# Graph-attention pass: a ring of four gathered groups, two of them in the memory of the node rows

### What does this kernel compute?

```python
h = (x @ W).reshape(N, H, C)                      # x here after the layer norm
a_src = jnp.einsum('nhc,hc->nh', h, att_src)
a_dst = jnp.einsum('nhc,hc->nh', h, att_dst)
e = jax.nn.leaky_relu(a_src[src] + a_dst[dst], negative_slope=0.2)
m = jax.ops.segment_max(e, dst, num_segments=N)
p = jnp.exp(e - m[dst])
denom = jax.ops.segment_sum(p, dst, num_segments=N)
alpha = p / (denom[dst] + 1e-16)
out = jax.ops.segment_sum(alpha[:, :, None] * h[src], dst, num_segments=N)
...
x = x + _L0_gnn_ref(_layernorm(x, axis=-1), edge_index, ...)   # relu(out + bias)
```

### What was edited?

The ring gets four places. Two of them are views of `g.X`, the node rows held on chip, which `gat_sum` doesn't read; their 33 of 49 tiles are overwritten. `gat_finish` loads these 33 tiles again from the input, one transfer behind the load of h in each of its first five steps, and VectorE waits for both. The rings of indices, one-hot matrices and flags, which have the same constant, get a fourth place too.

```diff
-RING = 3
+RING = 4
+HELD = 2
 WROW = D + 2 * HEADS
-assert GROUPS * GB == C and GROUPS % RING == 1
+assert GROUPS * GB == C
+XT = HELD * GB * WROW // D
...
-        rows = sb("rows", [P, RING, GB, WROW])
+        kept_rows = sb("rows", [P, RING - HELD, GB, WROW])
+        held_rows = g.X[:, 0:XT, :].rearrange("p t d -> p (t d)").rearrange("p (z k w) -> p z k w", z=HELD, k=GB)
...
+        def ring(z):
+            z = z % RING
+            return held_rows[:, z] if z < HELD else kept_rows[:, z - HELD]
...
                     from_first(pool, product, (n - RING) * GB + U * (q + 1))
...
-                        pool.indirect_dma_start(rows[:, z, k, :], None, g.gtable,
+                        pool.indirect_dma_start(ring(z)[:, k, :], None, g.gtable,
...
                 sp.dma_start(h[:, i % 2], rows[:, i, :, 0:D]).then_inc(rows_in[i % 2], 16)
+                first, end = G * i, min(G * i + G, XT)
+                if first < end:
+                    sp.dma_start(g.X[:, first:end, :], g.inp["x"][first * P:end * P, :].rearrange("(t p) d -> p t d", p=P)).then_inc(rows_in[i % 2], 16)
...
-                dve.wait_ge(rows_in[i % 2], 16 * (i // 2 + 1))
+                dve.wait_ge(rows_in[i % 2], 16 * sum(1 + (G * j < XT) for j in range(i % 2, i + 1, 2)))
```

More of the change, by code:

```diff
@@ L65 @@
 GROUPS = C // GB
-RING = 3
+RING = 4
+HELD = 2
 WROW = D + 2 * HEADS
-assert GROUPS * GB == C and GROUPS % RING == 1
+assert GROUPS * GB == C
+XT = HELD * GB * WROW // D
+assert XT * D == HELD * GB * WROW and XT <= NT - 1
 def each(engine, body, n):
@@ L820, in gat_sum @@
         zero_ready, zeroed = sems(nc, s, "gs", "zero_ready zeroed")
-        landed = sems(nc, s, "gs", "landed0 landed1 landed2")
-        neg_in = sems(nc, s, "gs", "neg_in0 neg_in1 neg_in2")
+        landed = sems(nc, s, "gs", "landed0 landed1 landed2 landed3")
+        neg_in = sems(nc, s, "gs", "neg_in0 neg_in1 neg_in2 neg_in3")
         sb = lambda n, sh, d=F32: s.enter_context(nc.sbuf_tensor("gs_" + n, sh, d))
-        rows = sb("rows", [P, RING, GB, WROW])
+        kept_rows = sb("rows", [P, RING - HELD, GB, WROW])
+        held_rows = g.X[:, 0:XT, :].rearrange("p t d -> p (t d)").rearrange("p (z k w) -> p z k w", z=HELD, k=GB)
         idx = sb("idx", [P, RING, GB], U32)
@@ L864, in within @@
             return not isinstance(n, int) or lo <= n <= hi
+        def ring(z):
+            z = z % RING
+            return held_rows[:, z] if z < HELD else kept_rows[:, z - HELD]
         def slot_row(z, sl):
-            return rows[:, (z + (sl >= 8)) % RING, (sl + 8) % GB, :]
+            return ring(z - 3 + (sl >= 8))[:, (sl + 8) % GB, :]
         @block.sync
@@ L928, in step @@
                         from_first(act, sc_turned, G1)
-                        act.copy(sc[:, :, :], rows[:, (z - 1) % RING, :, D:D + H1].rearrange("p b h -> p h b")).then_inc(sc_ready, 1)
+                        act.copy(sc[:, :, :], ring(z - 1)[:, :, D:D + H1].rearrange("p b h -> p h b")).then_inc(sc_ready, 1)
                     if sl == 1 and c:
@@ L940, in step @@
                         act.wait_ge(arg_ready, S + 1)
-                        act.activation(rows[:, (z - 2) % RING, :, D:D + HEADS], arg[:, :, :], ACT.Exp).then_inc(exp_ready, 1)
+                        act.activation(ring(z - 2)[:, :, D:D + HEADS], arg[:, :, :], ACT.Exp).then_inc(exp_ready, 1)
                     if sl in (9, 11, 13, 15) and b:
@@ L955, in step @@
                         k0 = (sl + 8) % GB
-                        act.copy(ohf[:, (sl // U) % 2], oh[:, (z + (sl >= 8)) % RING, k0:k0 + U, :]).then_inc(ohf_ready, 1)
+                        act.copy(ohf[:, (sl // U) % 2], oh[:, (z - 3 + (sl >= 8)) % RING, k0:k0 + U, :]).then_inc(ohf_ready, 1)
                     if sl == 8:
@@ L1130, in step @@
                     if sl == 5 and c:
-                        k_arg = lc.mark(dve.tensor_tensor(arg[:, :, :], rows[:, (z - 2) % RING, :, D:D + HEADS], sp8[:, :, 0:HEADS], ALU.add))
+                        k_arg = lc.mark(dve.tensor_tensor(arg[:, :, :], ring(z - 2)[:, :, D:D + HEADS], sp8[:, :, 0:HEADS], ALU.add))
                     if sl == 6 and c:
@@ L1174, in step @@
                             k0 = (sl + 8) % GB
-                            four = rows[:, (z + (sl >= 8)) % RING, k0:k0 + U, :]
+                            four = ring(z - 3 + (sl >= 8))[:, k0:k0 + U, :]
                             part = four[:, :, 0:2 * HD].rearrange("p k (h c) -> p k h c", h=2)
```

### What did one profiled run look like?

How to read it: one execution, slowest core, us unless ns; L and a number is a source line. 1 busy time by engine, 2 the same in 40 slices (tenths; PEclk the granted TensorE clock), 3 DMA queues, 4 the chain that set the end, 5 groups by cost and what they waited for, 6 DMA issues and landing times. The chain is left out here.

```text
span 6026.0 us, 70000 instructions
## 1 busy us (share of the span) xinstructions
PE 4242.6 (70%) x18152; PEld 3136.8 (52%) x18152; DVE 2770.6 (46%) x7322; ACT 1981.1 (33%) x5006; POOL 2287.1 (38%) x2356
## 2 busy tenths in 40 slices
PE   4376776766632049972307999999999997629992
PEld 3244444444422038861105777677777886616651
DVE  2488888878886211114305777533332332610104
ACT  1244444444532013320004666433333332211112
POOL 0366666666647767767772000100010010030004
PEclk8657656666665559986758999999999998769996
DMA  2643434343320137752102333533335332121213
GB/s 86 199 123 109 114 107 114 111 112 109 86 63 0 56 113 210 211 172 80 31 0 72 102 101 99 182 101 101 100 111 169 96 98 70 46 85 56 74 44 92
DMA packets 618026, 603.74 MB, mean 100 GB/s; under 512 B 151544, under 2 KB 541081, under 8 KB 617651
## 3 DMA queue, kind: packets, MB, share of 16 engines
q1 hardware_dynamic: 501064, 333.49, 18.6%
q0 software_dynamic: 110320, 259.57, 14.7%
q10 hardware_dynamic: 6268, 6.40, 0.3%
HBM read 428.62 MB, written 171.37 MB: 100 GB/s over the span
## 5 line engine op out<-in xcount | busy, mean ns | idle before, releaser
L1932 PE MATMUL gl_ps<-hp,gl_wide 128*128 128x512 f32 x7203 | 1735.8, 398 | 300.1 <-ACT gl_wide L1991 293.0
L1932 PEld LDWEIGHTS gl_ps<-hp,gl_wide 128*128 128x128 f32 x7203 | 1345.9, 188 | 633.1 <-ACT gl_wide L1991 297.3
L1024 PE MATMUL gs_ps<-gs_rows,gs_ohf 128*128 128x260 f32 x1760 | 878.7, 626 | 394.2 <-DVE gs_rows L1177 352.7
L911 POOL DMA_INDIRECT gs_rows<-gtable,gs_idx x880 | 918.1, 1043 | 572.6 <-PE gs_ps L1024 294.4
L1991 ACT CAST gl_wide<-gl_adj 128x512 fp32r<-128x512 uint8 (+2 forms) x1274 | 757.4, 596 | 1075.7 <-PE gl_ps L1932 711.6
L1292 POOL DMA_INDIRECT adj<-value,place x832 | 856.1, 1029 | 310.3 <-issue 268.8
L1024 PEld LDWEIGHTS gs_ps<-gs_rows,gs_ohf 128*128 128x128 f32 x1760 | 447.0, 295 | 509.7 <-issue 436.6
L1991 DVE CAST gl_wide<-gl_adj 128x512 fp32r<-128x512 uint8 (+2 forms) x637 | 262.2, 412 | 721.6 <-PE gl_ps L1932 668.9
L1894 POOL DMA_DIRECT2D parts<-gl_parts x98 | 56.9, 581 | 1224.0 <-DVE gl_parts L2071 1213.4
L961 ACT ACTIVATE gs_rows<-gs_rows 128x64 f32<-128x64 f32 x1760 | 488.2, 338 | 0.0
L2037 DVE TENSOR_TENSOR gl_cs<-gl_cs,gl_adj 128x512 f32<-128x512 f32 (+2 forms) x624 | 411.8, 660 | 60.9 <-DMA gl_adj<-adj 5.1
(11 more groups left out here) (379 smaller groups left out, 5209.1 us busy)
## 6 DMA issues: line engine op xcount, KB each, us to landing
gl_adj<-adj SPq DMA_DIRECT2D x1617, 64.0 KB, 1.9
m_w<-in_L_ffn_W SPq DMA_DIRECT2D x114, 512.0 KB, 5.1
adj<-gs_zero SPq DMA_DIRECT2D x49, 784.0 KB, 4.4
parts<-gl_parts POOLq DMA_DIRECT2D x98, 384.0 KB, 3.0
hp<-parts POOLq DMA_DIRECT2D x14, 1792.0 KB, 10.1
gl_own<-parts POOLq DMA_DIRECT2D x147, 128.0 KB, 3.6
n_w<-in_L_ffn_w SPq DMA_DIRECT2D x16, 1024.0 KB, 11.8
slots<-gs_zero SPq DMA_DIRECT2D x3, 4864.0 KB, 19.1
```

Of the source, the lines that this page charges most:

```text
L911: pool.indirect_dma_start(rows[:, z, k, :], None, g.gtable, bass.IndirectOffsetOnAxis(idx[:, z, k:k + 1], 0)).then_inc(landed[z], 16)
L1024: nc.tensor.matmul(ps[:, sl % U, 0:D + HEADS], ohf[:, (sl // U) % 2, sl % U, :], slot_row(z, sl)[:, 0:D + HEADS], start=True, stop=True).t ...
L1932: ins = nc.tensor.matmul(ps[:, bank(n, u), :], wide[:, (NT * n + j) % WR, u * P:(u + 1) * P], hp[:, j, :], start=j == 0, stop=j == NT - 1)
```

### How fast was the old version?

| | |
|---|---|
| time, median of 3 runs | 6032.4 us (6026.71 to 6033.19) |
| profiled execution, its own time | 6027.57 us |
| its span | 6026.0 us |
| first to last gather of the attention pass | 197.8 to 1687.4 us |
| first instruction of `gat_finish` | 1742.9 us |

### What happened to the run time?

Change in run time: -0.21%.

The kernel took 6018.35 us in the median after the change (6015.26 to 6022.56), and 6031.15 us before it in the same comparison: a ratio of 0.9979, 95% interval 0.9970 to 0.9988.

The account below looks back on a forecast made before the run. The prediction took the lockstep of VectorE, ScalarE and TensorE to bound the pass. Its terms, 0 for the pass, 1 us for its start and 0 for the reload, gave 6033 us, between 6023 and 6045.

Parts of the forecast that it names:

- The attention pass: The pass over the groups: expected 0 us, since only one of 55 executions at line 929 waited for a gather.
- a faster end: Gathers delaying the pass without a wait at line 929; given little, with faster by over 0.2% at 0.13.
- GpSimd's waits for TensorE's products: Attention pass, 400 to 1650 us: GpSimd's 232.1 us behind products were waits for places, off the path.
- in lockstep: VectorE, ScalarE and TensorE bound the pass; TensorE's 305.1 us of waiting for VectorE's scaling stays as it is.
- The start of the pass: Start of the attention pass: sixteen more gathers share the DMA engines with zero fills and flags, put at 1 us.
- The reload of the overwritten node rows: Next stage, `gat_finish`: first step begins 2 to 5 us later, hidden behind GpSimd's 25 us to spare, so 0.
- The rival: `gat_finish`: reloads hold up five steps by 8.7 us each, 25 of 43.5 us hidden; slower by over 0.2%: 0.14.

Follow-up runs that it names:

- those with two gathers left out: Kernel with indices copied a group earlier, without the third and fourth gather behind the third wait from the fifth group on: 6030.48 us, 0.9998 of before.

### Why was the prediction wrong?

The forecast was 6033 us, with 6023 to 6045 as its range; the kernel took 6018.35 us, 0.9979 of before.

**The attention pass: the step that failed.** I expected 0 us from it, because ScalarE, the first reader of gathered rows (line 929), waited for a gather once in 55 groups, and I said that a faster end would need "gathers that delay the pass without showing as a wait at line 929; I see none". They do delay it so. The observation held, one wait of 25.9 us before and after, and so did the reading that GpSimd's waits for TensorE's products lay off the path: with only a quarter of the gathers left, released by products, GpSimd stood behind products for 919.0 us (294.4 before), and the kernel took 0.9966 of before. What failed is the conclusion that an engine whose data is never waited for has no effect on the others' time, and with it that VectorE, ScalarE and TensorE, which work through the groups in lockstep, keep their pace. Instead the pass ended 6.3 us earlier in the profiled executions, and VectorE's stop at one register load was 97 ns shorter in the mean of 43 iterations.

**The main cause** is where in VectorE's iteration the gathers run. In every iteration VectorE loads four registers with tile numbers, behind its last instruction on the edge arguments, and stands still until they are there. In the kernel before, that load ended about 0.36 us behind the start of this instruction when the DMA engines carried no zero fill (SyncE fills a DRAM table with zeros, 784 KB in most iterations), 0.96 to 1.04 us with a fill in flight, and 1.09 to 1.28 us when a gather was started just ahead of the fill. With three places the products of the group that lay in a place release its gathers, products are locked to VectorE's work, and a gather stood ahead of the fill, with the long load behind it, in 23 of 43 iterations. With four places ScalarE's copy of the indices releases them, in one burst whose place in the iteration leaves that spot free: no gather stood there, and 1 of 43 loads was long. Shown by runs: four places with the old releases took 0.9996 of before (0.9987 to 1.0005), so the memory and the longer rings give nothing. Four places with the indices copied a group earlier, so that products release the gathers again but the last of a group starts 34.1 us ahead of its reader (29.1 in the changed kernel), took 0.9999 (0.9990 to 1.0008), so the lead gives nothing. That same kernel with three of a group's sixteen gathers moved away from the fill, still released by products and nothing left out, took 0.9976 (0.9965 to 0.9986). The fourth place made the kernel faster by a shift of the gathers' times, not by their lead.

**What stays open.** The load directly accounts for some 6 us (143 ns x 43) of the 12.6 us by which 43 iterations of the kernel with four places and the old releases outlast those of the changed kernel in their traces. Some 5 us more are VectorE's wait for TensorE's transposed scores. TensorE's mean granted clock was 0.787 to 0.791 in the kernels without the gain and 0.795 to 0.801 in those with it (a mean over its two levels, 0.5 and 1.0, that is 1.2 and 2.4 GHz), and no run separated cause from effect there. Nor did a run take the load away by itself; that it is the load through which the gathers act rests on the records. It is 97 to 143 ns longer in the mean in the kernels without the gain (the one before, the old releases, the early indices, and those with two gathers left out) than in the changed one. Outside VectorE's waits no other step differs by more than some 20 ns, but for the last instruction on the edge arguments, which a gather beside it lengthens: with that gather left out the instruction took 0.20 us instead of 0.41, and the kernel still took 0.9998 of before.

**The start of the pass.** I put sixteen more gathers beside the fills at 1 us. The first four groups were read 0.7 to 1.5 us later than before, but the pass's very first gather already started 0.8 us later (198.6 against 197.8 us), and by the eleventh group the two kernels were level. So the number came out about right by luck: at most 0.7 us of it could be the extra gathers', and no run shows that it was.

**The reload of the overwritten node rows.** I expected the first step of the next stage 2 to 5 us late and hidden behind GpSimd, which had 25 us to spare. It waited 3.23 us, and GpSimd still ended the stage, 22.5 us behind VectorE (1842.07 against 1819.57 us). The outcome was right, though the transfers were longer than the 4.7 to 8.7 us that I had taken from the load of h: the reloads landed 7.2 to 12.3 us behind their issue. The rival, five steps held up by a whole transfer each for 6051 us, did not come: only the first step waited.

### What carries over to other kernels?

That a transfer's reader never waits only says that its result isn't late; it doesn't say that the transfer costs nothing while it runs. Look at what the engines in the lockstep load at that moment, here four registers with tile numbers, and at idle time whose named releaser had long ended. A change that shifts when transfers are issued is to be judged by what it shifts them onto, and it may be had without the memory of the change: here moving three gathers behind a later wait, in a kernel with four places, gave the whole gain (whether three places would do was not tried).

### What did the runs show of the hardware?

- VectorE's load of four registers from on-chip memory took longer beside the core's DMA traffic, and VectorE stood still behind it: 0.34 us without a zero fill in flight, 0.94 to 1.0 us in the median with one, 1.17 us with one and a gather started just ahead of it. How the gather acts is not shown: in most of those iterations of the kernel before, its packets began only about 1.6 us behind the start of the last instruction on the edge arguments, when the load had ended. The Trainium skill, page "SBUF — State Buffer", section "SBUF: two separate sides", says that engine ports and DMA ports can't contend with each other. VectorE's arithmetic agrees: between the kernel before and the changed one, no step outside its waits but this load differed by more than 13 ns in the mean, though their gathers run at different times. The register load does not go by it, and there the measurement decides. The page "Runtime: NRT & Kernel Launch" of the Trainium skill, section "Instruction fetch mechanics", puts a register load that the runtime injects at about 200 ns a register. The kernel's own quiet loads went differently: one took 0.34 us for four registers and another 0.32 us for a single one.
- A gather and VectorE instructions beside it went slower together: the last instruction on the edge arguments took 408 ns in the median with a gather there and 195 ns in the kernels that had moved or dropped it, the gather up to 1.57 instead of 0.95 us. It looked like the obvious cause and was worth nothing: with the instruction back at 0.20 us the kernel took 0.9998 of before.
- The zero fills cost each of some 44 iterations about 0.6 us on that load (0.96 - 0.36), by an estimate from these two figures 26 us if all of it lies on the path. Moving them out of the pass was not tried.
